# Attention in a decoder layer: the next chunk's first scores are issued inside the last unit, and reads, stores and the residual change places

## What was changed

Six things change. The scores of a chunk's unit 0 are issued in unit 7 of the chunk before, ahead of that unit's `turn`. ScalarE reads the output tile before the PT copy instead of behind it. Every slot now has an early list, placed ahead of `weigh`, and a late one, placed behind it; A v moves from unit 2 to unit 4, and F y and F x1T go behind `weigh`. The filling products are counted anew, three of them ahead of unit 7's scores. The high and low key parts are stored after half of the query spreads instead of after all, with a semaphore of their own. VectorE's residual and variance run behind unit 6 (before, they ran behind unit 5 and ahead of unit 6), and ScalarE writes the normalised rows in unit 7 instead of unit 6.

```diff
 SLOTS = [
-    ["A xT", "F mT", "A xS"],
-    ["A q", "A k0"],
-    ["A k1", "A v"],
-    ["F sel", "A vm"],
-    [],
-    ["F aT", "F y"],
-    [],
-    ["F x1T"],
+    (["F mT", "A xT"], ["A xS"]),
+    (["A q", "A k0"], []),
+    (["A k1"], []),
+    (["F sel", "A vm"], []),
+    (["A v"], []),
+    (["F aT"], ["F y"]),
+    ([], []),
+    ([], ["F x1T"]),
 ]
-FILL = (1, 1, 2, 2, 3, 1, 3, 2)
+FILL = (0, 0, 1, 2, 1, 0, 4, 2)
+FILL_FIRST = (0, 0, 0, 0, 0, 0, 0, 3)
...
# SyncE
-                sp.wait_ge(parts_stored, 80 * m + 48)
-                spread_parts(QS, k.q_parts, (0, 1), q_spread)
+                sp.wait_ge(q_stored, 48 * m + 48)
+                spread_parts(QS, k.q_parts, 0, 0, q_spread)
                 sp.wait_ge(hi_made, 3 * m + 3)
-                store_part(k.k_parts, khi, 0)
+                store_part(k.k_parts, khi, 0, k_stored)
...
-                store_part(k.k_parts, klo, 1)
-                sp.wait_ge(parts_stored, 80 * m + 80)
-                spread_parts(KS, k.k_parts, (0, 0), k_spread)
+                store_part(k.k_parts, klo, 1, k_stored)
+                spread_parts(QS, k.q_parts, 1, 1, q_spread)
+                sp.wait_ge(k_stored, 32 * m + 32)
+                spread_parts(KS, k.k_parts, 0, 0, k_spread)
+                spread_parts(KS, k.k_parts, 0, 1, k_spread)
...
# TensorE
                 for u in range(UNITS):
-                    if scores:
-                        if u == 0:
-                            score(0)
-                        if u + 1 < UNITS:
-                            score(u + 1)
+                    if scores and FILL_FIRST[u]:
+                        fill(u, FILL_FIRST[u])
+                    if scores and u + 1 < UNITS:
+                        score(c, u + 1, par)
+                    if prepare and u + 1 == UNITS:
+                        score(c + 1, 0, nxt)
                     if (scores and u >= 1) or (u == 0 and finish):
                         turn(u)
-                    names = ATTENTION.now(u, prepare, finish)
-                    for name in names[:2]:
+                    early, late = (ATTENTION.now(u, prepare, finish, part) for part in SLOTS[u])
+                    for name in early:
                         item(name)
                     if (scores and u >= 2) or (u < 2 and finish):
                         weigh(u)
-                    for name in names[2:]:
+                    for name in late:
                         item(name)
...
# ScalarE
                 for u in range(UNITS):
                     g = UNITS * c + u
+                    if u % 2 == 0 and ((scores and u >= 4) or (finish and u <= 2)):
+                        read_out(u)
                     if (scores and u >= 1) or (u == 0 and finish):
                         act.wait_ge(turned, g)
                         wait(act, weighed, g - 2)
                         act.copy(PT[:, (u - 1) % 2], psP[:]).then_inc(turned_kept, 1)
-                    if u % 2 == 0 and ((scores and u >= 4) or (finish and u <= 2)):
-                        read_out(u)
...
-                    if u == 6 and finish:
+                    if u == 7 and finish:
                         act.wait_ge(shift_made, c)
...
# VectorE
                 for u in range(UNITS):
-                    if finish and u == 6:
-                        variance()
                     if scores:
                         unit(u)
...
-                    if finish and u == 5:
+                    if finish and u == 6:
                         residual()
+                        variance()
```

More of the change, by code:

```diff
@@ L101, in at, with now @@
         return n % 2, n // 2 + 1
-    def now(self, u, prepare, finish):
-        return [n for n in self.slots[u] if (prepare if n[0] == "A" else finish)]
-ATTENTION = Plan(SLOTS)
+    def now(self, u, prepare, finish, part=None):
+        return [n for n in (self.slots[u] if part is None else part) if (prepare if n[0] == "A" else finish)]
+ATTENTION = Plan([early + late for early, late in SLOTS])
 spare_bank = ATTENTION.at
@@ L201, in attention @@
         hi_made = sem("high_parts_made")
-        parts_stored = sem("query_and_key_parts_stored")
+        q_stored, k_stored = sem("query_parts_stored"), sem("key_parts_stored")
         q_spread, k_spread = sem("query_rows_spread"), sem("key_rows_spread")
@@ L257, in spread_queries_and_keys, with store_part, spread_parts @@
                 wait(sp, k_spread, 128 * m)
[L259 to L268, removed]
+                def store_part(rows, parts, number, done):
+                    sp.dma_start(rows[par, :, number].rearrange("j r n -> r j n"), parts[:].rearrange("p b l -> p (b l)")).then_inc(done, 16)
+                def spread_parts(tile, rows, first, copy, done):
+                    for j in range(4):
+                        row = 32 * j + 2 * HD * copy
+                        block = rows[par, j, first:first + 2]
+                        sp.dma_start(tile[row:row + 2 * HD, par].rearrange("p t b l -> p (t b l)"),
+                                     block.rearrange("a (d t) n -> (a d) (t n)", t=4)).then_inc(done, 16)
                 sp.wait_ge(hi_made, 3 * m + 1)
-                store_part(k.q_parts, qhi, 0)
-                store_part(k.q_parts, qhi, 2)
+                store_part(k.q_parts, qhi, 0, q_stored)
+                store_part(k.q_parts, qhi, 2, q_stored)
                 b, n = spare_bank(c, "A q")
                 sp.wait_ge(emptied[b], n)
-                store_part(k.q_parts, qlo, 1)
+                store_part(k.q_parts, qlo, 1, q_stored)
                 wait(sp, scored, UNITS * c)
-                sp.wait_ge(parts_stored, 80 * m + 48)
-                spread_parts(QS, k.q_parts, (0, 1), q_spread)
+                sp.wait_ge(q_stored, 48 * m + 48)
+                spread_parts(QS, k.q_parts, 0, 0, q_spread)
                 sp.wait_ge(hi_made, 3 * m + 3)
-                store_part(k.k_parts, khi, 0)
+                store_part(k.k_parts, khi, 0, k_stored)
                 for name in ("A k0", "A k1"):
@@ L428, in item, with score @@
                     last.then_inc(filled[b], 1)
-                def score(u):
+                def score(cc, u, side):
                     t, jp = u // 2, u % 2
                     if u == 0:
-                        pe.wait_ge(q_spread, 128 * (c + 1))
-                        pe.wait_ge(k_spread, 128 * (c + 1))
-                    wait(pe, scores_read, UNITS * c + u - 1)
+                        pe.wait_ge(q_spread, 128 * (cc + 1))
+                        pe.wait_ge(k_spread, 128 * (cc + 1))
+                    wait(pe, scores_read, UNITS * cc + u - 1)
                     for tt in range(4):
@@ L441, in score, with fill @@
                                 last = pe.matmul(psS[u % 2][L * b2:L * b2 + L, jj, SW * tt:SW * (tt + 1)],
-                                                 QS[32 * j:32 * j + 32, par, tt, b, :],
-                                                 KS[32 * j:32 * j + 32, par, tt, b, :], start=True, stop=True)
+                                                 QS[32 * j:32 * j + 32, side, tt, b, :],
+                                                 KS[32 * j:32 * j + 32, side, tt, b, :], start=True, stop=True)
                     last.then_inc(scored, 1)
+                def fill(u, count):
+                    wait(pe, turned_kept, UNITS * c + u - 1)
+                    for _ in range(count):
+                        pe.matmul(psP[:].rearrange("p q l -> p (q l)"), QS[:, par, 0, 0:2, :].rearrange("p b l -> p (b l)"),
+                                  QS[:, par, 1].rearrange("p b l -> p (b l)"), start=True, stop=True)
                 def turn(u):
                     g = UNITS * c + u - 1
+                    fill(u, FILL[u % UNITS] + (2 if c == NCH - 1 else 0))
                     wait(pe, turned_kept, g)
-                    for _ in range(FILL[u % UNITS] + (2 if c == NCH - 1 else 0)):
-                        pe.matmul(psP[:].rearrange("p q l -> p (q l)"), QS[:, par, 0, 0:2, :].rearrange("p b l -> p (b l)"),
-                                  QS[:, par, 1].rearrange("p b l -> p (b l)"), start=True, stop=True)
                     pe.wait_ge(probs, g + 1)
@@ L513, in item @@
                     elif name == "A q":
-                        wait(act, parts_stored, 80 * (c + 1))
+                        wait(act, q_stored, 48 * (c + 1))
+                        wait(act, k_stored, 32 * (c + 1))
                         act.activation(qhi[:], bank[:].rearrange("p (b l) -> p b l", l=L), ACT.Identity,
```

## The program it belongs to

```python
# x: (128, 64, 128), 16 heads of 8
QK_s = einsum(Q, K[:, :, sample_idx]) * scale          # 35 sampled keys
M = QK_s.max(-1) - QK_s.mean(-1)
top_idx = top_k(M, 25)
attn = softmax(einsum(Q[top_idx], K) * scale)
out = broadcast(V.mean(over rows)); out[top_idx] = attn @ V
x = layernorm(x + out @ Wo + bo)
...   # gated experts, then routed experts, each with a residual and a layer norm
```

## The kernel as it stood

| | before |
|---|---|
| median of 3 runs | 1355.34 us (1353.19 to 1356.04) |
| the profiled execution's own time | 1353.6 us |
| its span | 1351.8 us |
| TensorE busy | 1178.8 us (87%) |
| VectorE busy | 1015.4 us (75%) |
| ScalarE busy | 711.7 us (53%) |
| GpSimd busy | 461.5 us (34%) |
| mean granted TensorE clock | 0.921 of full speed |

### Profiler output for the unedited kernel

The page is one execution under the profiler, slowest core; times in us unless marked ns, Lnnn a source line. Parts: engine busy times, 40 slices in busy tenths (PEclk is TensorE's granted clock), DMA queues, the critical chain, the costliest instruction groups (busy, mean ns, idle before and its releaser), DMA issues. The chain is left out here.

```text
span 1351.8 us, 26761 instructions
## 1 busy us (share of the span) xinstructions
PE 1178.8 (87%) x9362; PEld 883.2 (65%) x9362; DVE 1015.4 (75%) x2624; ACT 711.7 (53%) x1378; POOL 461.5 (34%) x421
## 2 busy tenths in 40 slices
PE   2688888888888888399999999999977999999996
PEld 1466666656665565277777777777756877777774
DVE  1477767777667776378888888888855888898896
ACT  1355555555555554245555555464544566666664
POOL 1012111111111121166566656666641233323332
PEclk9788878888788888599999999999997999999999
DMA  2444444443344340233343333333305444455441
GB/s 78 100 104 105 105 100 100 105 115 102 94 103 107 97 106 15 71 117 108 109 127 95 100 115 128 95 92 122 112 17 141 134 133 132 139 133 135 134 139 32
DMA packets 116406, 141.84 MB, mean 105 GB/s; under 512 B 33073, under 2 KB 69809, under 8 KB 116273
## 3 DMA queue, kind: packets, MB, share of 16 engines
q1 hardware_dynamic: 116272, 140.14, 38.3%
HBM read 113.80 MB, written 26.28 MB: 104 GB/s over the span
## 5 line engine op out<-in xcount | busy, mean ns | idle before, releaser
L887 POOL TENSOR_TENSOR hl<-hg,hh 128x512 fp32r<-128x512 f32 x176 | 235.6, 1349 | 172.8 <-ACT hh L985 172.1
L985 ACT CAST hh<-hg 128x512 fp32r<-128x512 f32 x256 | 158.2, 618 | 182.6 <-DVE hg L1052 182.5
L1052 DVE SCALAR_TENSOR_TENSOR hg<-psH,gs 128x512 f32<-128x512 f32 x256 | 175.5, 686 | 57.2 <-PE psH L949 50.8
L554 ACT COPY PT<-psP 128x512 f32<-128x512 f32 x128 | 74.5, 582 | 156.2 <-PE psP L455 156.2
L616 DVE TENSOR_REDUCE nmax<-psS 128x8 f32<-128x512 f32 x128 | 87.3, 682 | 66.3 <-PE psS L441 66.3
L1335 ACT ACTIVATE sg<-psgate 128x512 f32<-128x512 f32 x144 | 85.7, 595 | 87.5 <-PE psup L1296 83.6
L469 PE MATMUL psO<-VB,PT 128*64 128x18 f32 x2048 | 98.1, 227 | 31.9 <-ACT O L547 31.9
L469 PEld LDWEIGHTS psO<-VB,PT 128*64 128x64 f32 x2048 | 87.0, 158 | 59.3 <-ACT PT L554 42.9
L1381 DVE TENSOR_TENSOR tu<-sg,cwb 128x512 f32<-128x512 f32 x128 | 93.9, 734 | 42.1 <-issue 24.0
L1275 POOL TENSOR_TENSOR hl<-hg,hh 128x512 fp32r<-128x512 f32 x48 | 66.6, 1388 | 164.3 <-ACT hh L1342 162.3
L332 POOL TENSOR_TENSOR rstd<-vare,minus_half 128x4 f32<-128x4 f32 x16 | 16.3, 1018 | 311.7 <-DVE vare L701 311.7
(11 more groups left out here) (183 smaller groups left out, 2748.4 us busy)
## 6 DMA issues: line engine op xcount, KB each, us to landing
gs<-gate_rows SPq DMA_DIRECT2D x128, 256.0 KB, 4.0
cwb<-cw_rows SPq DMA_DIRECT2D x256, 128.0 KB, 3.2
KS<-k_parts SPq DMA_DIRECT2D x128, 100.0 KB, 4.1
QS<-q_parts SPq DMA_DIRECT2D x128, 64.0 KB, 2.6
xr<-x_rows SPq DMA_DIRECT2D x32, 256.0 KB, 2.7
xin<-in_x SPq DMA_DIRECT2D x32, 128.0 KB, 2.8
q_parts<-qhi SPq DMA_DIRECT2D x32, 128.0 KB, 2.2
att<-vm_rows SPq DMA_DIRECT2D x32, 128.0 KB, 3.0
```

The costliest lines, as they stand in the source:

```text
L887: pool.tensor_tensor(hl[:, u % 4], hg[:, u % 4], hh[:, u % 4].bitcast(F32), ALU.subtract).then_inc(lo_made["gpsimd"], 1)
L985: act.copy(hh[:, u % 4], hg[:, u % 4]).then_inc(hi_made, 1)
L1052: stt(hg[:, u % 4], psH[g % HELD][:], 0.0, gs[:, u // 2], ALU.max, ALU.mult).then_inc(gated, 1)
```

## Timing with the edit

New time over old: 1.069, so slower.

The time rose to 1448.42 us (median of 4 runs, 1443.62 to 1451.33) against 1354.26 us of the kernel before in the same comparison: a ratio of 1.069, with a 95% interval of 1.066 to 1.072. The loss is 94 us. The profiled execution's span is 1446.0 us.

A forecast was written before the change was run, and what follows sets the result against it. The prediction took TensorE, in program order and waiting for ScalarE's copies, to set the attention stage's pace. Gains of 8 + 10.6 + 7 less 10 us made about 16 us, hence 1339 us, range 1312 to 1358.

The forecast's parts named there:

- The mis-sized step: Chunk's end: transposes of x1 wait about 1.7 us for the normalised rows instead of 0.95 us, some 10 us lost.
- VectorE's wait for the transposed measures: Before a chunk's first unit: VectorE's 2.85 us idleness goes, but it then waits for these measures; credited nothing.
- That idle stretch: TensorE's wait at a chunk's end before the transposes of x1, thought still to let the clock fall; no separate price.
- The earlier read of the output tile: Reading it (0.28 us) ahead of the PT copy shortens each of TensorE's 28 waits for O, 8 us gained.
- the late F y: F y placed behind the weighing covers TensorE's wait for attT, 10.6 us gained.
- the fewer fills: Two filling products fewer in each of 14 chunks, at a third of 0.82 us each, some 7 us gained.
- The good side: Chunk boundary: fills and scores hold the clock up, some 3 us a chunk, time near 1300 us.
- The rival: Unit 7: next chunk's scores wait for key rows, 1.5 us in 14 chunks, 21 us, about 1360; slower overall 0.18.

## Afterwards

### Why the prediction was wrong

It forecast 1339 us, and the kernel took 1448 us, 94 us more than before instead of 16 us less. The main cause is two waits of TensorE per chunk, each of about 2 us, around which its clock falls to the lower level; the first is new, the second was 0.95 us before. One lies in unit 4, where A v (the value projection of the next chunk) waits for a spare bank that VectorE frees only behind its own unit 4. The other lies at the chunk's end, where the transposes of x1 wait for the normalised rows, since residual, variance and their writing were moved to later places. Of the 94 us, 79 us are TensorE being busy longer over slightly fewer products. With both items back in their old places, and the rest of the change kept, the kernel took 1317 us, 131 us less than the change as a whole.

- **The missing step: the bank of A v.** The prediction listed what the change removes and moves, and gave A v's move to unit 4 no term at all. The two banks go round by an item's place in the list, and the reordering put A v on the bank of F sel (the transposes of the chosen queries), which VectorE releases in that same unit. That is a wait of 1.7 to 2.2 us in each of 14 chunks, 28.7 us in all, with a slow stretch of about 13.5 us at each. Swapping two names in unit 3's list, so that A v gets the bank that ScalarE frees, gave 71 us back; putting A v back into unit 2 gave the same 71 us.
- **The mis-sized step: the normalised rows.** It saw that the transposes of x1 would wait longer and took 1.7 us instead of 0.95 us, some 10 us in all. The wait was 2.25 us, 29.3 us against 12.4 us over 13 chunks. The term still misses most of the price: with residual, variance and rows in their old places the kernel took 1364 us, 85 us less than the change as a whole. With the rest of the change in place the wait is then about 0.2 us at most, and the clock no longer falls at the chunk's end; the late rows kept that fall alive. That the rows would come only after the last exponential was right, but not because of VectorE: in the chunk shown all that they need of it and of GpSimd was ready 3.3 us before ScalarE, behind that exponential, began to write them. Which of the three moves costs the time was not tried one by one. Nor did the term count what lies behind. VectorE's wait for the transposed measures, foreseen as no gain, became a loss: these now come behind the late rows, and the wait grew from 15.8 to 57.5 us; with the three back in place it was 16.4 us.
- **The clock.** "That idle stretch still lets the clock fall, I think" was right, and then was left without a price, since the fall was there before too. The attention's time at the lower level went from 171.5 to 356 us. With filling products in the two waits, which make nothing ready sooner, the kernel took 1372 us: 76 us came back, of the 131 us that the two items cost. The other 55 us were not taken apart. The Trainium skill, on the page "TensorE: Matmul & The Clock Gate", section "HAM oscillation — how this bites in real kernels", describes a kernel whose loop lets TensorE idle for its operands in every round, so that every round starts at the slow clock and pays for it anew. This trace agrees in the pattern: 31 slow stretches against 17 before, two in nearly every chunk. But that kernel waits for a DMA, and this one for VectorE and ScalarE, about 2 us at a time.
- **The gains were real.** The earlier read of the output tile (8 us), the late F y (10.6 us) and the fewer fills (7 us) were put at about 26 us before the loss at x1. The waits for O and for attT did go (26.5 us to 0.2 us for O, more than the 8 us given to it), with the old filling counts alone put back the kernel took 9 us more (1457.6 us), and with the two waits undone it was 37 us faster than before. The good side, near 1300 us if fills and scores hold the clock up through the boundary, lies close to that kernel's 1317 us, but by luck: its profile has 165.5 us of slow clock against 171.5 us before, so the clock did not hold.
- **The rival was the wrong one.** The next chunk's scores inside unit 7 were feared to wait for the key rows. The trace has one such wait, of 12.3 us in the first chunk. With both items in their old places such waits do come: five more, 10 us in all.

The two costs don't add up: 71 us and 85 us came back one at a time, 131 us together. With A v on the other bank the clock still fell 27 times in the stage, often a few microseconds later. And in four of the 14 chunks the clock fell some 1.2 us ahead of A v's wait (in the chunk after the one shown at 238.0 us), after a unit in which TensorE also waits 0.82 us for the choice. So the wait alone does not set off every fall; what share unit 3 has in them was not tried. Nor was it measured alone what the early scores, the early read and the late F y are each worth.

### What to carry to other kernels

When items move in a list whose buffers go round by place, write down for every item who emptied its buffer last and when; a move changes that for items that were not touched. Price a new wait of TensorE not by its length alone but by the clock level of what comes behind it: here two waits of about 2 us cost some 9 us a chunk (131 us over 14 chunks). Where filling products lie matters: inside the two waits they gave 76 us back, while the old counts, ahead of the transposes, gave nothing (1457.6 us against 1448.4 us). And when a result comes late, find out whose list holds it back before moving its maker: the normalised rows waited for their turn on ScalarE, not for VectorE.

### What the runs showed of the hardware

The granted clock fell around a wait of only about 2.2 us: in the chunk shown it fell at 200.5 us, less than 1 us after the transposes that ended at 199.7 us, with TensorE busy 1.32 us in the window from 198 to 200 us. It then stayed at the lower level until 214 us, though TensorE was busy 2.00 us of 2 in every window from 206 us to 214 us. A product over 512 columns follows that level: four at 211.25 us, in this slow stretch, took 1.89 us, and in the kernel with filling products in the waits eight at 429.68 us, at full speed, took 1.90 us.
